# Expert weights split by accumulating transfers instead of VectorE subtractions

### Which function is being tuned?

```python
emb = W_word[src] + W_pos[:seq_len][None, :, :] + W_seg[seg]
h = (emb - mu) * jax.lax.rsqrt(var + LN_EPS) * gamma + beta     # 16 x 128 tokens, 256 wide
h = h + attention(_layernorm(h), Wq, Wkv, Wproj)                # 16 heads, 4 key/value heads
h = h + experts(_layernorm(h), W_gate, b_gate, W1, b1, W2, b2)
# experts:
scores = xf @ W_gate + b_gate
topk_val, topk_idx = jax.lax.top_k(scores, 2)                   # of 8 experts
hid = jax.nn.relu(jnp.einsum('nd,edh->neh', xf, W1) + b1)       # W1, W2: 8 x 256 x 256
y = jnp.einsum('neh,ehd->ned', hid, W2) + b2
out = jnp.einsum('ned,ne->nd', y, w)                            # w: the gates, zero where not chosen
```

### What does the change do?

The host lays both weight arrays out as (2, 128, 8 x 256), so that a partition of a load is one contiguous line of 8 KB instead of eight of 1 KB. After each high part ScalarE writes its negative over the raw weights in the low tile, and in the next turn GpSimd issues a transfer that reads the piece of raw weights from HBM again and adds it onto that tile. VectorE's subtractions go; TensorE waits for the transfers.

```diff
@@ sync
-                    sp.dma_start(dst[:, k, :].bitcast(F32).rearrange("p (e d) -> p e d", e=EXPERTS),
-                                 src.rearrange("e (k p) d -> k p e d", p=P)[k]).then_inc(done, 16)
+                    sp.dma_start(dst[:, k, :].bitcast(F32), src[k]).then_inc(done, 16)
@@ gpsimd
+            def low_weights(i):
+                dst, src, c = (w1_lo, w2_lo)[i // PIECES], (w1, w2)[i // PIECES], i % PIECES
+                k, a = divmod(c * PIECE, EXPERTS * D)
+                pool.wait_ge(expert_weights_negated, i + 1)
+                nc.gpsimd.dma_start(dst[:, k, a:a + PIECE].bitcast(F32), src[k][:, a:a + PIECE],
+                                    accum_op=ALU.add).then_inc(expert_weights_cut[i // PIECES], 16)
...
                 if live(i + 3):
                     words(i + 3)
+                if live(i - 2):
+                    low_weights(i - 2)
                 if live(i - 4):
                     scatter(i - 4)
@@ tensor
-                    pe.wait_ge(expert_weights_cut, 16)
+                    pe.wait_ge(expert_weights_cut[1], 16 * PIECES)
...
-            pe.wait_ge(expert_weights_cut, 8)
+            pe.wait_ge(expert_weights_cut[0], 16 * PIECES)
@@ scalar, high_weights
                 copy(parts[0][:, c * PIECE:(c + 1) * PIECE], parts[1][:, c * PIECE:(c + 1) * PIECE].bitcast(F32),
                      expert_weights_high)
+                act.wait_ge(expert_weights_high, i + 1)
+                nc.scalar.activation(parts[1][:, c * PIECE:(c + 1) * PIECE], parts[0][:, c * PIECE:(c + 1) * PIECE].bitcast(F32),
+                                     ACT.Copy, scale=-1.0).then_inc(expert_weights_negated, 1)
@@ vector
-            def low_weights(parts, c, high):
-
-                a, b = c * PIECE, (c + 1) * PIECE
-                dve.wait_ge(expert_weights_high, high)
-                V.tensor_tensor(parts[1][:, a:b], parts[1][:, a:b].bitcast(F32), parts[0][:, a:b].bitcast(F32),
-                                ALU.subtract).then_inc(expert_weights_cut, 2)
...
-                if 0 <= i - 7 < PIECES:
-                    low_weights(w1_f, i - 7, i - 6)
...
-            for c in range(PIECES):
-                low_weights(w2_f, c, PIECES + c + 1)
```

More of the change, by code:

```diff
@@ L200, in attention_moe_program @@
         half_ready, vz_ready, filled = sem("half_ready"), sem("vz_ready"), sem("filled")
-        expert_weights_high, expert_weights_cut = sem("expert_weights_high"), sem("expert_weights_cut")
+        expert_weights_high, expert_weights_negated = sem("expert_weights_high"), sem("expert_weights_negated")
+        expert_weights_cut = sems("expert_weights_cut", 2)
         embedding_steps, rstd_ready, rstd2_ready = sem("embedding_steps"), sem("rstd_ready"), sem("rstd2_ready")
@@ L1363 @@
         "w_seg": a["L0_tok_W_seg"], "gamma": a["L0_tok_gamma"], "beta": a["L0_tok_beta"], "w_qkv": w_qkv,
-        "w_proj": w_proj, "w_gate": a["L0_ffn_W_gate"], "b_gate": a["L0_ffn_b_gate"], "w1": a["L0_ffn_W1"],
-        "b1": a["L0_ffn_b1"], "w2": a["L0_ffn_W2"], "b2": a["L0_ffn_b2"],
+        "w_proj": w_proj, "w_gate": a["L0_ffn_W_gate"], "b_gate": a["L0_ffn_b_gate"], "w1": a["L0_ffn_W1"].reshape(EXPERTS, KC, P, D).transpose(1, 2, 0, 3).reshape(KC, P, EXPERTS * D),
+        "b1": a["L0_ffn_b1"], "w2": a["L0_ffn_W2"].reshape(EXPERTS, KC, P, D).transpose(1, 2, 0, 3).reshape(KC, P, EXPERTS * D), "b2": a["L0_ffn_b2"],
         "seg_rows": a["mask_BS_i2_0"][0:2 * FIRST].reshape(1, -1), "consts": cf, "consts_bf": cb,
```

### Where does the old version spend its time?

The page is one execution under the profiler, slowest core; times in us unless marked ns, Lnnn a source line. Parts: engine busy times, 40 slices in busy tenths (PEclk is TensorE's granted clock), DMA queues, the critical chain, the costliest instruction groups (busy, mean ns, idle before and its releaser), DMA issues.

```text
span 289.8 us, 5855 instructions
## 1 busy us (share of the span) xinstructions
PE 215.7 (74%) x1402; PEld 154.5 (53%) x1402; DVE 209.6 (72%) x717; ACT 128.7 (44%) x263; POOL 132.2 (46%) x127
## 2 busy tenths in 40 slices
PE   0406397599999999999987841079999999999100
PEld 0204152346564647474625541069899999999100
DVE  1075565839889999996956457948788888888494
ACT  1002348367969787878676120023334343333000
POOL 2618765542746876150614536103454455445400
PEclk9999879989999999999999575569999999999755
DMA  6842516998323422020201103533344444542698
GB/s 225 236 98 36 71 19 158 359 322 289 43 34 38 103 42 76 1 75 0 74 11 64 55 36 134 142 93 111 109 129 142 122 128 125 143 122 79 226 349 306
DMA packets 30024, 35.69 MB, mean 123 GB/s; under 512 B 3876, under 2 KB 27689, under 8 KB 29740
## 3 DMA queue, kind: packets, MB, share of 16 engines
q1 hardware_dynamic: 18556, 19.48, 21.9%
q0 software_dynamic: 7440, 12.10, 17.5%
q10 hardware_dynamic: 4000, 3.77, 4.1%
HBM read 22.84 MB, written 13.42 MB: 125 GB/s over the span
## 4 chain that ended last, share of the span: by engine, by line
PE 61%; DMA 13%; issue 10%; POOL 7%; DVE 6%; ACT 1%; SPq 1%; DVEq 0%; POOLq 0%; ACTq 0%
PE ps L464 6%; PE ps L640 6%; PE ps L611 6%; PE ps L465 6%; PE ps L466 6%; PE ps L535 5%; PE ps L518 5%; PE ps L520 4%; POOL h L378 4%; PE ps L474 4%; PE ps L705 3%; DMA w_lo<-w 3%; PE ps L552 3%; PE ps L726 2%; DVE h L1312 2%
## 5 line engine op out<-in xcount | busy, mean ns | idle before, releaser
L446 POOL DMA_INDIRECT y_rows<-yd,to_row x39 | 38.4, 984 | 50.9 <-DVE yd L1305 46.9
L427 POOL DMA_INDIRECT x_rows<-rows,dest x32 | 31.6, 986 | 35.4 <-DVE dest L1163 27.8
L783 ACT ACTIVATE prob<-ps,rn 128x512 f32<-128x512 f32 x64 | 38.6, 685 | 9.0 <-PE ps L520 9.0
L770 ACT ACTIVATE xT_hi<-ps 128x256 fp32r<-128x256 f32 x39 | 15.0, 384 | 45.0 <-PE ps L705 44.4
L378 POOL DMA_INDIRECT h<-w_word,widx x16 | 25.2, 1575 | 9.1 <-DMA h<-w_pos 5.3
L640 PE MATMUL ps<-wq,xT 128*128 128x384 f32 x64 | 26.1, 558 | 3.8 <-ACT xT L770 3.8
L400 POOL TENSOR_TENSOR rstd<-var_e,half 128x2 f32<-128x2 f32 x16 | 13.3, 828 | 28.9 <-DVE var_e L974 28.9
L464 PE MATMUL ps<-w_hi,xT_hi 128*128 x78 | 26.0, 333 | 0.4 <-DVE xT_lo L1264 0.4
L1264 DVE TENSOR_TENSOR xT_lo<-ps,xT_hi 128x256 fp32r<-128x256 f32 x39 | 16.5, 424 | 13.3 <-ACT xT_hi L770 13.1
L705 PE MATMUL ps<-cf,qst 128*128 128x128 f32 x78 | 16.2, 291 | 12.8 <-DMA qst<-x_rows 12.8
L464 PE MATMUL ps<-w_hi,yT_hi 128*128 x78 | 25.2, 323 | 0.2
(11 more groups left out here) (134 smaller groups left out, 544.6 us busy)
## 6 DMA issues: line engine op xcount, KB each, us to landing
qst<-x_rows SPq DMA_DIRECT2D x39, 129.0 KB, 2.3
w_lo<-w SPq DMA_DIRECT2D x4, 1024.0 KB, 10.6
biases<-b SPq DMA_DIRECT2D x2, 1024.0 KB, 13.8
prob<-y_rows SPq DMA_DIRECT2D x4, 512.0 KB, 5.6
later<-y_rows SPq DMA_DIRECT2D x8, 256.0 KB, 7.2
out<-h ACTq DMA_DIRECT2D x8, 256.0 KB, 3.7
h<-w_pos SPq DMA_DIRECT2D x3, 512.0 KB, 11.0
x_rows<-pad_rows SPq DMA_DIRECT2D x1, 903.0 KB, 16.3
```

Source lines behind the costliest of these rows:

```text
L427: nc.gpsimd.indirect_dma_start(out=x_rows, out_offset=bass.IndirectOffsetOnAxis(ap=dest[:, t, k:k + 1], axis=0), in_=rows[:, t % (2 * RBUF ...
L446: nc.gpsimd.indirect_dma_start(out=y_rows, out_offset=bass.IndirectOffsetOnAxis(ap=to_row[:, t:t + 1], axis=0), in_=slot_y[:, n, :], in_of ...
L783: nc.scalar.activation(prob[:, a, g, :], bank(S_BANK + g), ACT.Exp, scale=rn[:, p % 2, c:c + 1]).then_inc(probs_ready[a], 1)
```

### What were the times without the change?

| | |
|---|---|
| median of 3 runs | 292.4 us (292.37 to 294.1) |
| profiled execution | 291.65 us, span 289.8 us |
| TensorE busy | 215.7 us (74%) |
| VectorE busy | 209.6 us (72%) |
| ScalarE busy | 128.7 us (44%) |
| GpSimd busy | 132.2 us (46%) |
| chain that ended last | PE 61%, DMA 13%, issue 10%, POOL 7%, DVE 6%, ACT 1% |
| slices of 7.245 us from 43.5, 50.7, 58.0 | 158, 359, 322 GB/s |
| weight loads `w_lo<-w` | 4 of 1024 KB, 10.6 us to landing |
| slot loads `qst<-x_rows` | 39 of 129 KB, 2.3 us to landing |
| GpSimd busy in turns of 15 us, 62 to 138 us | 4.6 to 11.7 us |

### What did the forecast say?

ScalarE's wait for the first weight load, to 55.8 us, then TensorE to about 147 us, was taken as the chain. 292.4 - 1.9 (load) + 1.1 (first added pass) = 291.6 us; predicted 291.5, range 289.2 to 293.6.

### Did it help?

New time over old: 1.0068, so slower.

The kernel after took 294.41 us (median of 8 runs, 293.01 to 295.21) against 292.34 us for the kernel before in the same runs (median of 8): a ratio of 1.0068, 95% interval 1.0036 to 1.0099. It is slower by about 2 us. The profiled execution took 293.81 us, with a span of 291.8 us.

A forecast was written before the change was run, and what follows sets the result against it.

The forecast's parts named there:

- the faster load: First weight load: long contiguous lines end it near 53.9 instead of 55.8 us, 1.9 us gained.
- The negation's price: First of eight added ScalarE passes, on the chain ahead of the input copy: costs 1.1 us with its wait.
- The slack in the later turns: Steady turns: ScalarE idles 0.74 us; later passes fit, the input copy 0.4 us late but before the exponentials.
- the worth of the subtractions: Eight VectorE subtractions removed, the last four a 4.63 us block; all off the chain, so given nothing.
- The named way to the slower side: Accumulating 512 KB transfers hold up gathers and scatters of their queue half a microsecond in six turns: about 295 us.

### Why was the prediction wrong?

The prediction was 291.5 us (range 289.2 to 293.6) from 292.4 - 1.9 + 1.1; measured were 294.41 us. The time moved the other way and left the range.

**The main cause.** ScalarE's first negation, 1.06 us, stands between the landing of the first weights and the copy of the input for which TensorE waits. In the kernel after, TensorE's products of q, k and v begin 2.78 us after ScalarE's first high part, before 1.68 us, and no later stage takes that delay up in full. With only this negation put behind the copy, the other seven and all eight accumulating transfers left in place, the kernel took 292.09 us, ratio 0.9995 to before; with it done three times it took 295.72 us, ratio 1.0130.

**The step that failed: the faster load, "1.9 us gained".** Two megabytes were divided by 359 GB/s, 2 us were added, and the landing was put at 53.9 us. But 359 GB/s was a rate of the old layout: the same sum gives 7.8 us for the load before the change too, which took 9.78 us. The gain was the error of the sum. Measured from SyncE's issue to ScalarE's first high part, the load took 9.78 us before, 9.70 us with the new layout alone, and 10.22 us in the kernel after. The layout alone took 292.45 us, ratio 0.9999. SyncE's timelines of before and after (start, us, instruction) show what the long lines did change:

```profile
46.00 7.21 SPq L321 DMA_DIRECT2D w_lo<-w  x4
```

```profile
46.17 2.13 SPq L322 DMA_DIRECT2D w_lo<-w  x4
```

The four loads are issued in 2.13 instead of 7.21 us. Before, the last of them was issued by 53.2 us and the bias transfers by 56.5; now everything is in the queue by 51 us. The windows over the load, of before and of after (window, length, busy times, TensorE's clock, DMA share, GB/s):

```profile
46.00:55.80 9.80, 6.79 (x50) 3.31 (x50) 7.37 (x22) 4.84 (x11) 4.36 (x4) 1.00 0.98 284
```

```profile
46.00:56.40 10.40, 7.03 (x52) 3.36 (x50) 8.00 (x25) 5.06 (x12) 3.87 (x3) 1.00 0.95 321
```

That is 284 x 9.8 = 2.8 MB before and 321 x 10.4 = 3.3 MB after, until the same 2.1 MB had landed. The higher rate went to transfers that nobody was waiting for yet. With those held back until the first weights were in, the load took 9.20 us, against 9.58 to 10.22 us in the six executions with long lines and the later transfers behind, so sharing explains 0.4 to 1.0 us. The rest was a fixed part taken too small: at 359 GB/s the bytes take 5.8 us, so by this estimate 3.4 us of the 9.20 go to beginning, landing and the gathers alongside, where 2 us had been allowed from a 129 KB load. In that run only 131 GB/s flowed between 49 and 50 us, after the issue at 48.21, and 73 GB/s between 56 and 57 us, ahead of the first use at 57.41.

The Trainium skill, "DMA: Bandwidth & Descriptors", Specifications, asks for transfers of at least 512 B for line rate; lines of 1 KB already meet that. The trace nearly agrees: 382 to 386 GB/s flowed between 53 and 56 us before the change, and 398 to 426 GB/s with lines of 8 KB between 54 and 57 us. The Trainium skill, "DMA: Bandwidth & Descriptors", Queues, rings and completion order, says that a DMA engine goes round between the queues that have work for it, packet by packet. The trace agrees as far as that the gathers that GpSimd issued at 46 and 53 us moved beside the load: 0.26 MB of GpSimd's queue between 46 and 58 us, before and after.

**The negation's price was right in size.** 1.1 us were predicted for it, 2.78 - 1.68 = 1.10 us were measured. With the load's gain set to zero the sum would have been 293.5 us. The measured interval reaches from 293.4 to 295.2 us, so the 0.9 us above that sum may be scatter: two other kernels that keep this pass ahead of the copy, one with all later loads held back until the first weights were in and one without the accumulating transfers, came to ratios of 1.0041 and 1.0034, and 1.1 us is a ratio of 1.0038.

**The slack in the later turns was read rightly.** The later negations were to fit into ScalarE's idle time. The lag of 2.79 us at the score products behind the first late input was still 2.79 us some 85 us later, and the turns stayed at 14.94 us with TensorE always busy.

**So was the worth of the subtractions, put at nothing.** VectorE lost 8.1 us of busy time; with one negation out of the way the kernel without them (292.09 us) was as fast as the one with them.

**The named way to the slower side was the wrong one.** Half a microsecond per turn was feared from the accumulating transfers. With the transfers left out the kernel took 294.23 us, ratio 1.0034 (1.0005 to 1.0063), slower than before all the same; with them, and one negation moved, it was at 0.9995 (0.9963 to 1.0028).

**What stays open.** TensorE's products took 5.46 us after and 4.44 us before, because the granted clock was at half (1.2 of 2.4 GHz) for longer: 0.50 from 58 to 60 us before, from 58 to 64 us after. This doesn't decide the time: with the layout alone they took 5.46 us at a ratio of 0.9999, without the transfers 4.21 us at 1.0034. If more than the 1.1 us was lost, how it divides between this clock, the landing and the stretch behind the eighth pair's attention wasn't told apart; from that pair's `rden` to the end of the span the profiled executions of the eight kernels differ by 1.8 us. Untested is also ScalarE's order itself: in the kernel after TensorE had transposed that input by 52.2 us, and the copy stood behind the wait for the weights until 58.44 us. No run put the copy ahead of that wait.

### What carries over to other kernels?

When a load ends a wait, what stands between its landing and the work it releases is paid: put only what that work needs there, and let further preparation of the data follow. A load in a busy queue isn't its bytes over the rate of that slice plus the fixed part of a small load; try such a sum on the load as it stands, whose time is in the trace, before forecasting with it. The same pass of 1.05 us was free in seven turns and cost the whole loss in one, so look at each place where an added instruction lands, not at the engine's busy share.

### What did the runs show of the hardware that wasn't expected?

- Four loads of 1 MB took SyncE 7.21 us to issue with 1 KB lines and 2.13 us with 8 KB lines, and the first 2 MB landed no sooner (9.78 and 9.70 us).
- 2 MB with nothing of its own queue behind it still took 9.20 us to the first instruction that used it.
- An accumulating transfer of 512 KB cost GpSimd 1.16 us (median) to issue and landed after 6.2 us in the median, with no effect on the turns (14.94 us, before 14.92 to 14.98).
- In the kernel after TensorE idled for 4.5 us ahead of the products; its granted clock was 1.00 until 57 us and 0.50 from 58 to 64 us. Over the kernels the products took between 4.21 and 5.46 us, not in the order of the idle time ahead of them: 4.21 after 4.06 us, 5.46 after 3.43.
